# Two PSUM banks for scores, two for transposes, and VectorE in pairs of units

## The diff under test

Scores of a unit now go to bank u mod 2 and its transposes to bank 2 + u mod 2. The next pair's scores wait until VectorE has read the last pair's scores; a transpose waits for the copy of the unit two before it. VectorE treats two units in a row, one pair ahead of the two copies. ScalarE is released after two heads of a unit, not after four. `values` runs two units behind `turn` (it was one), and `inverse`, `weigh` and the side steps are shifted by about a step.

```diff
-                    act.wait_ge(sb_ready, b * UNITS + (u + 1))
...
                     for h in range(HQ):
+                        if h % 2 == 0:
+                            act.wait_ge(sb_ready, b * (2 * UNITS) + (2 * u + 1 + h // 2))
...
-            def scores(b, par, u, freed):
+            def scores(b, par, u, taken):
...
-                if freed is not None:
-                    pe.wait_ge(pt_ready, freed)
+                if taken is not None:
+                    pe.wait_ge(sb_ready, taken)
...
-                        mm = nc.tensor.matmul(bank[q][:, c * 2 * W:(c + 1) * 2 * W].rearrange("p (e k) -> p e k", e=2),
+                        mm = nc.tensor.matmul(bank[q % 2][:, c * 2 * W:(c + 1) * 2 * W].rearrange("p (e k) -> p e k", e=2),
...
-            def turn(b, u):
+            def turn(b, u, early):
+                if not early:
+                    pe.wait_ge(pt_ready, b * UNITS + (u - 1))
                 pe.wait_ge(p_ready, b * UNITS + (u + 1))
                 for h in range(HQ):
-                    tr = transpose(bank[u % NQ][:, h * W:(h + 1) * W], prob[:, u % NB, h])
+                    tr = transpose(bank[2 + u % 2][:, h * W:(h + 1) * W], prob[:, u % NB, h])
...
-                        scores(b2, par if u2 > u else 1 - par, u2, None if first_ and u == 0 else b * UNITS + u)
-                    turn(b, u)
-                    if u:
-                        values(b, par, u - 1, first_)
+                        scores(b2, par if u2 > u else 1 - par, u2, b * (2 * UNITS) + (2 * u + 4))
+                    turn(b, u, first_ and u < 2)
+                    if u >= 2:
+                        values(b, par, u - 2, first_)
                     elif not first_:
-                        values(b - 1, 1 - par, UNITS - 1, False)
+                        values(b - 1, 1 - par, UNITS - 2 + u, False)
...
-                i.then_inc(sb_ready, 1)
+                    if h % 2 == 1:
+                        i.then_inc(sb_ready, 1)
...
-                nc.vector.tensor_copy(pt_s[:, u % 2], bank[u % NQ][:]).then_inc(pt_ready, 1)
+                nc.vector.tensor_copy(pt_s[:, u % 2], bank[2 + u % 2][:]).then_inc(pt_ready, 1)
...
-                    if ahead(b, u, last, 1):
-                        b2, u2 = ahead(b, u, last, 1)
-                        biased(b2, u2, first_ and 1 <= u2 < NB)
+                    if u % 2 == 0 and ahead(b, u, last):
+                        b2, u2 = ahead(b, u, last)
+                        biased(b2, u2, first_ and 2 <= u2 < NB)
+                        biased(b2, u2 + 1, first_ and 2 <= u2 < NB)
                     copy_pt(b, u, first_ and u < 2)
                     n = u // NQ - 1
-                    if u % NQ == 0:
...
+                    if u % NQ == 3:
+                        inverse(b, par, n + 1, first_ and n + 1 == 0)
+                    if u % NQ == 2:
                         if n >= 0:
                             weigh(b, par, n, first_ and n < 2)
...
-                    for s in steps(u, first_, last):
+                    for s in steps(u + 2, first_, last):
```

More of the change, by code:

```diff
@@ L266, in flat @@
             return v.rearrange("p a d -> p (a d)")
[L272 to L301, removed]
+        SIDE = {2: ("stats0",),
+                3: ("stats1",),
+                5: ("norm0",),
+                6: ("norm1", "o0"),
+                7: ("o1", "add0"),
+                8: ("o2", "add1"),
+                9: ("o3", "add2"),
+                10: ("add3",),
+                11: ("turn_prep", "copy_prep", "r_stats0"),
+                12: ("r_stats1",),
+                13: ("k0", "copy_k0"),
+                14: ("k1", "r_norm0", "copy_k1"),
+                15: ("r_norm1",),
+                17: ("turn_route",),
+                18: ("copy_route",),
+                20: ("logits", "q0", "copy_q0"),
+                21: ("q1", "copy_q1"),
+                22: ("choose0",),
+                23: ("choose1", "v0"),
+                24: ("rank", "copy_v0"),
+                25: ("choose2", "v1"),
+                26: ("choose3", "place", "copy_v1"),
+                27: ("v2", "v3"),
+                28: ("copy_v2",),
+                29: ("copy_v3",)}
@@ L302, in macaron_kernel @@
+        SIDE_LAST = {6: ("o0",), 7: ("o1", "add0"), 8: ("o2", "add1"), 9: ("o3", "add2"), 10: ("add3",), 11: ("r_stats0",),
+                     12: ("r_stats1",), 14: ("r_norm0",), 15: ("r_norm1",), 16: ("turn_route",), 17: ("copy_route",),
+                     19: ("logits",), 20: ("choose0",), 21: ("choose1",), 22: ("rank", "choose2"),
+                     23: ("choose3", "place")}
         PREP = ("stats0", "stats1", "norm0", "norm1", "turn_prep", "copy_prep", "k0", "k1", "copy_k0",
@@ L308, in steps, with ahead @@
             return [s for s in (SIDE_LAST if last else SIDE).get(u, ()) if not (last if s in PREP else first_)]
[L310 to L314, removed]
+        def ahead(b, u, last):
+            if u + 2 < UNITS:
+                return b, u + 2
+            return None if last else (b + 1, u + 2 - UNITS)
         def two_by_two(eng, batch):
@@ L726, in batch @@
                             copy_values(b - 1, 1 - par, NWIN - 1)
-                    for s in steps(u - 2, first_, last):
+                    for s in steps(u - 1, first_, last):
                         if s == "copy_route":
@@ L1044, in _ @@
             two_by_two(pe, batch)
+            values(B - 1, 1, UNITS - 2, False)
             values(B - 1, 1, UNITS - 1, False)
@@ L1379, in biased @@
                 for h in range(HQ):
-                    i = nc.vector.tensor_tensor_reduce(out=sbias[:, u % NB, h], in0=bank[u % NQ][:, h * W:(h + 1) * W],
+                    i = nc.vector.tensor_tensor_reduce(out=sbias[:, u % NB, h], in0=bank[u % 2][:, h * W:(h + 1) * W],
                                                        in1=nbias[:, head_at(u % NQ, h)], scale=1.0, scalar=BIG,
                                                        op0=ALU.add, op1=ALU.min, accum_out=nmax[:, u % NB, h:h + 1])
-                i.then_inc(sb_ready, 1)
+                    if h % 2 == 1:
+                        i.then_inc(sb_ready, 1)
             def copy_pt(b, u, early):
@@ L1464, in _ @@
             biased(0, 0, True)
+            biased(0, 1, True)
             two_by_two(dve, batch)
-            inverse(B - 1, 1, NWIN - 1)
             weigh(B - 1, 1, NWIN - 1)
```

## The computation

```python
starts = jnp.arange(n_win) * STRIDE              # STRIDE 64, W 128: 7 windows of 128 rows
idx = starts[:, None] + jnp.arange(W)
qw, kw, vw = q[:, :, idx], k[:, :, idx], v[:, :, idx]          # 16 heads of 16
scores = jnp.einsum('bhnqd,bhnkd->bhnqk', qw, kw) * scale + pos_bias[None, :, None]
probs = jax.nn.softmax(scores, axis=-1)
ow = jnp.einsum('bhnqk,bhnkd->bhnqd', probs, vw)
merged = zeros.at[:, :, flat].add(ow)            # then divided by how often a row was covered
return ctx @ Wo + bo
```

## The kernel as it stood

| | |
|---|---|
| time, median of 3 (lowest to highest) | 1593.85 us (1586.73 to 1598.47) |
| the profiled execution's own time / its span | 1598.39 us / 1596.6 us |
| busy over the span: TensorE, VectorE, ScalarE | 83%, 57%, 41% |
| chain of work that ended last: TensorE, VectorE, ScalarE, issue | 60%, 13%, 6%, 8% |
| mean granted TensorE clock | 0.906 of full speed |
| `biased` (L1381), one head | 285 ns, x896 |
| exponential (L718), one head | 390 ns, x896 |
| copy of a unit's transposes (L1390) | 689 ns, x224 |
| exponentials that lie in 640 to 1160 us of the span | 681 (170 units) |

### Profiler output for the unedited kernel

The page is one execution under the profiler, slowest core; times in us unless marked ns, Lnnn a source line. Parts: engine busy times, 40 slices in busy tenths (PEclk is TensorE's granted clock), DMA queues, the critical chain, the costliest instruction groups (busy, mean ns, idle before and its releaser), DMA issues.

```text
span 1596.6 us, 33058 instructions
## 1 busy us (share of the span) xinstructions
PE 1321.0 (83%) x8771; PEld 850.8 (53%) x8772; DVE 916.6 (57%) x3765; ACT 653.4 (41%) x2339; POOL 244.3 (15%) x286
## 2 busy tenths in 40 slices
PE   4411899999995898988898988889885599999996
PEld 4411466666663455555555555555554266666664
DVE  5789444444442567777777767777764344444442
ACT  1115222222222475757566655757552122222221
POOL 4223000101102001020202111020202110010010
PEclk9999999999997697979789887989866699999998
DMA  8501531000002201020101001020105212000000
GB/s 302 192 27 40 192 120 50 16 13 13 16 13 73 56 2 47 2 61 1 49 15 48 15 26 38 1 61 2 48 1 218 74 57 63 13 16 13 13 16 14
DMA packets 51247, 81.37 MB, mean 51 GB/s; under 512 B 6912, under 2 KB 34816, under 8 KB 51136
## 3 DMA queue, kind: packets, MB, share of 16 engines
q1 hardware_dynamic: 44320, 61.29, 12.1%
q0 software_dynamic: 6816, 18.81, 3.3%
HBM read 45.81 MB, written 27.97 MB: 46 GB/s over the span
## 4 chain that ended last, share of the span: by engine, by line
PE 60%; DVE 13%; issue 8%; ACT 6%; POOL 2%; DMA 1%; DVEq 1%; SPq 0%; ACTq 0%; POOLq 0%
PE bank L806 24%; PE bank L758 10%; PE bank L824 8%; PE bank L938 6%; ACT w_all L718 4%; DVE w_all L1381 4%; PE bank L895 3%; DVE w_all L1390 2%; PE bank L922 2%; PE bank L962 2%; DVE hb L1220 2%; PE bank L973 2%; ACT sl L637 2%; PE bank L909 1%; PE bank L772 1%
## 5 line engine op out<-in xcount | busy, mean ns | idle before, releaser
L718 ACT ACTIVATE w_all<-w_all 128x128 f32<-128x128 f32 x896 | 348.3, 390 | 255.8 <-DVE w_all L1381 249.9
L806 PE MATMUL bank<-w_all,xt 128*128 x1680 | 391.4, 383 | 12.2 <-DVE xt L1232 3.5
L806 PEld LDWEIGHTS bank<-w_all,xt 128*128 128x128 f16 x1680 | 165.4, 98 | 197.4 <-issue 38.3
L1390 DVE COPY w_all<-bank 128x512 f32<-128x512 f32 x224 | 154.4, 689 | 170.8 <-PE bank L758 170.4
L1220 DVE SCALAR_TENSOR_TENSOR hb<-bank,ew,sl 128x512 f32<-128x512 f32 x140 | 105.1, 751 | 211.5 <-ACT sl L637 211.5
L1381 DVE CUSTOM_DVE_ANT_0 w_all<-bank,w_all 128x128 f32<-128x128 f32 x896 | 205.5, 285 | 15.3 <-issue 6.8
L824 PE MATMUL bank<-w_all,ht 128*128 x1680 | 206.1, 273 | 1.2 <-DVE yt L1245 1.2
L758 PE MATMUL bank<-ident,w_all 128*128 128x128 f32 x896 | 171.8, 323 | 37.9 <-ACT w_all L718 36.8
L637 ACT ACTIVATE sl<-bank,back 128x512 f32<-128x512 f32 x140 | 95.9, 685 | 239.4 <-PE bank L806 229.3
L758 PEld LDWEIGHTS bank<-ident,w_all 128*128 128x128 f32 x896 | 117.3, 163 | 111.8 <-ACT w_all L718 78.0
L824 PEld LDWEIGHTS bank<-w_all,ht 128*128 128x128 f16 x1680 | 164.2, 98 | 19.4 <-issue 1.7
(11 more groups left out here) (168 smaller groups left out, 1606.2 us busy)
## 6 DMA issues: line engine op xcount, KB each, us to landing
big<-sorted_rows SPq DMA_DIRECT2D x70, 130.5 KB
saved<-w_all SPq DMA_DIRECT2D x16, 512.0 KB
w_all<-saved SPq DMA_DIRECT2D x4, 2048.0 KB, 14.7
w_all<-mid SPq DMA_DIRECT2D x9, 512.0 KB, 3.6
big<-in_L_attn_hidden_states SPq DMA_DIRECT2D x8, 512.0 KB, 4.1
w_all<-in_L_ffn_gate_w SPq DMA_DIRECT2D x8, 512.0 KB
w_all<-in_L_ffn_up_w SPq DMA_DIRECT2D x8, 512.0 KB
w_all<-in_L_ffn_down_w SPq DMA_DIRECT2D x8, 512.0 KB
```

The costliest lines, as they stand in the source:

```text
L718: a = nc.scalar.activation(prob[:, u % NB, h], sbias[:, u % NB, h], ACT.Exp, bias=nmax[:, u % NB, h:h + 1], scale=-1.0, accum_out=rsum[:, ...
L806: mm = nc.tensor.matmul(bank[2 * e + w][:], xt[:, hx, c, :], flat(gu16[:, bass.ds(g * E + e, 1), w, hw, c, :]), start=(i == 0), stop=(i == ...
L1390: nc.vector.tensor_copy(pt_s[:, u % 2], bank[u % NQ][:]).then_inc(pt_ready, 1)
```

## On the chip

New time over old: 0.967, so faster.

The changed kernel took 1547.69 us (median; 1527.04 to 1550.44) against 1593.2 us of the kernel before, run beside it: a ratio of 0.967, 95% interval 0.957 to 0.978, faster by 45.5 us. The ratio leaves out the change's slowest run (1550.44 us), which counts as one in the slower of two states; the medians alone give 0.971. The profiled execution after has a span of 1546.2 us, 50.4 us less than before.

What follows compares the result with a forecast made beforehand. In the attention no engine was taken as full; a loop of waits through TensorE, VectorE and ScalarE set the pace. 1594 us less 75 (40 from idle time, 35 from the clock) gave about 1519 us, between 1465 and 1572.

Steps and rivals of the forecast that it cites:

- Half of TensorE's idle time goes, 40 us of about 80: In the attention, TensorE's waits for ScalarE and for VectorE's copies shrink, saving 40 us of about 80 us idle.
- The clock rises from 0.86 to about 0.92 with fewer gaps, worth about 35 us: TensorE's granted clock in the attention rises, saving some 6% of roughly 600 us busy, about 35 us.
- The long side steps still stop the others: In the attention, long side steps on VectorE and ScalarE still stop other engines, so only half the idle time goes.
- The bias work of two units in front of the copies would keep TensorE waiting, 1640 us: Slower case in the attention: TensorE waits for copies, say 0.4 us in each of 112 pairs; slower by over 1%: 0.08.

## Afterwards

### Why the prediction was right in direction and too large

The main cause of the gain: TensorE stood idle less, because a whole pair of units now lies between VectorE's bias work and the transposes, and the scores go as soon as bias work has read their bank. Over the attention stage TensorE's idle time fell from 86.2 to 54.5 us. Its waits for exponentials, ahead of the transposes, fell from 36.8 to 12.9 us; its waits ahead of the scores, for copies before and for bias work after, fell from 47.6 to 30.0 us; and 9.2 us of waits of the transposes for copies are new. ScalarE's waits for VectorE fell from 249.9 to 161.7 us with it. The stage shortened by 46.8 us (680.0 to 633.2), of which 31.7 us are idle time and 12.8 us the clock; outside of it the span changed by less than 4 us.

The gain needs the two main parts together, and neither has it alone. With the separate banks but VectorE one unit ahead as before, the kernel took 1857.45 us; with VectorE in pairs but the scores held back for the copies as before, 1689.92 us; both were slower than the 1592 us of the kernel before. With bias work two units ahead but singly between the copies it took 1650.88 us: two score banks are enough here only if VectorE has two copies to do while TensorE refills them. ScalarE's release by half units showed no gain: without it, 1538.14 us and the same ratio to the kernel before, 0.967. Not tested alone were the product with the values one unit later, which stood in all of these kernels, and the earlier place of VectorE's side steps other than the residual additions.

Forecast were 75 us, 40 from idle time and 35 from the clock; 45.5 us came.

- **Half of TensorE's idle time goes, 40 us of about 80.** Right in mechanism and nearly in size: 31.7 of 86.2 us went.
- **The clock rises from 0.86 to about 0.92 with fewer gaps, worth about 35 us.** This is the term that failed. The mean clock of the stage went from 0.84 to 0.85 and brought 12.8 us, little more than the 10 us or so by which runs of one kernel differ. There were fewer gaps, but enough were left: 1.8 us ahead of the scores that TensorE makes at step 4 of a batch's 28 and 1.2 to 3.4 us ahead of those at step 6, both in four of the eight batches, and 1.2 to 1.3 us ahead of the transposes of unit 16 in seven. Of the 16 falls to the low clock in the stage, 13 began during a wait of TensorE of 0.9 us or more or just after one. Six of the falls lasted about 20 us, and in most of these TensorE was busy nearly all the time (19.74 of 20 us from 728 to 748 us, at a clock of 0.52). The loss to the clock did not shrink in proportion to the idle time: by 12%, where the idle time shrank by 37%. Twenty-eight idle transposes of a constant in each batch, put where TensorE waited, lifted the stage's clock to 0.94 and the kernel to 1517.1 us, though TensorE had 33 us more to do: the clock was there to be gained, as supposed, but the change did not gain it.
- **The long side steps still stop the others.** Right, and the change added to it. VectorE's residual additions now came before the output projection that they wait for and stood 35.3 us in wait in the attention stage, in the kernel before none there. With them one step later the kernel took 1508.83 us, 39 us less than the change. Yet TensorE's idle time fell by only 6 us there, and the loss to the clock by 39 us, from 90.9 to 51.7. The idle transposes won 31 us with the wait left in place. The same gap of 1.2 us ahead of the transposes of unit 16, which stands six times in each profile, was followed by a fall of the clock four times in the change and never with the later additions. Why the clock held in the one and not in the other stays open.
- **The bias work of two units in front of the copies would keep TensorE waiting, 1640 us.** This did not happen. The copies did come later, but transposes have two banks and the product with the values runs two units behind; TensorE waited 9.2 us in the whole stage for copies ahead of transposes. The order feared was the one that made two score banks work.

The Trainium skill, in "TensorE: Matmul & The Clock Gate", section "HAM oscillation — how this bites in real kernels", describes a kernel whose TensorE waits in every round and starts each round at the low clock. The trace agrees in that most falls, 13 of 16 in the change, came with a wait of TensorE or just after one; it differs in that not every wait had a fall: after the wait of 1.2 us ahead of the transposes of unit 16 the clock fell four times of six in the change and not once of six with the later additions.

### What to carry to other kernels

Count buffers and order together: here fewer banks for the producer were enough only because the consumer had other work between two uses (two copies, 1.37 us, against a refill of 1.06 us at full clock). Split a busy share into work at full clock, idle time and loss to the clock before promising a gain; here the loss to the clock (90.9 us) was larger than the idle time (54.5 us) after the change, and it had shrunk by 12.8 us where the idle time shrank by 31.7. When an engine's lead is changed, look again at each side step on it: one that waits for another engine may now come before what it waits for.

### What the runs showed of the hardware that was not expected

A small step on VectorE was held up by GpSimd. The timeline of the change (start, us, engine, line, operation):
```profile
605.22 2.39 DVE L1406 TENSOR_SCALAR w_all<-w_all 128x256 f32<-128x256 f32 x1
605.27 2.19 POOL L576 TENSOR_TENSOR stage<-stage,w_all 128x1024 f32<-128x1024 f32 x1
```
This VectorE step takes 0.353 us as a rule (median of 56). In six batches of the change it ran beside GpSimd's addition of the output bias, took 2.03 to 2.39 us and ended about 0.15 us after that addition. In the kernel before, where `inverse` stood a step later, its longest was 0.76 us; in two batches it met that addition near its end, took 0.55 and 0.73 us and ended about 0.15 us after it as well. The next pair's bias work stands behind this step, and in four of the six batches, right after it, comes the gap of 1.2 to 3.4 us ahead of the scores made at step 6. No run moved this step alone, so its price in the total is not known. The Trainium skill, in "SBUF — State Buffer", section "SBUF: two separate sides", says that VectorE and GpSimd share a pair of ports under an exclusive lock, so that a GpSimd instruction and a VectorE instruction of certain kinds can block one another for a whole instruction; the trace agrees, in all six batches the two end within 0.2 us of each other.
